# Inputs queued in order of need, first head sums in four column groups, repeated biases and new engine orders in a two-layer attention and expert kernel

## What was changed

- TensorE's list: the zero products between the first pieces (1, 4 and 3) are gone; 18 stay at the start, 4 stand before the first expert. `value:0` and the queries come ahead of `key0:1`; the first scores are made in two pieces instead of four.
- The shift products contract over all 128 rows of a tile that is zero except for row 0, where they had one row.
- `fO` and `fD` become `fS`: a value product for two heads and a ones product for the same two heads go to four different column groups. The two halves' denominators lie in two banks and are inverted apart, 64 rows each.
- The biases `bo`, `bg`, `bv` come from HBM repeated over 128 rows (in `late` and `ctx_w`), in place of products with ones (`wob`, `rows`) and of GpSimd's `bv_wide`; VectorE adds `bv` while it copies the values out.
- The second part of `ctx_w` moves from ScalarE's queue to the third place of SyncE's.
- New orders on TensorE, ScalarE and VectorE, all through the kernel.

```diff
 ORDER = """
-fill:18,3,0 fill:1,6,1 key0:0 xT1:0,0 fill:4,5,2 q:0,0,1 q:0,0,0 key0:1 fA:0,1 fA:0,0 value:0 fA:1,1 fill:3,6,3 fT:0 fA:1,0 fBq:0
-fB:0,0 fT:1 fB:0,1 fD:0,0 fD:0,1 fB:1,0 fO:0,0 fB:1,1 wob:0,0 fD:0,2 xT1:0,1 fD:1,0 fD:1,1 fD:0,3 fO:1,0 fD:1,2 fD:1,3 fO:0,1 fO:1,1
-fO:1,2 fO:0,2 q:0,1,0 fO:0,3 fO:1,3 key1:0 wo:0,0 rows:0 A:0,1 xT2:0,0 value:1 H:0,0,0,0 lg:0,0 H:0,0,0,1 H:0,0,1,0 mT:0,1,0
...
+fill:18,3,0 key0:0 xT1:0,0 value:0 q:0,0,0 q:0,0,1 key0:1 fA:0 fA:1 fT:0 fBq:0 fT:1 fB:0,0 fB:0,1 fB:1,0 fS:0,0 fS:0,1
+fS:0,2 fS:0,3 fS:1,0 xT1:0,1 fS:1,1 fS:1,2 fS:1,3 key1:0 q:0,1,0 wo:0,0 value:1 A:0,1 xT2:0,0 fill:4,6,4
+H:0,0,0,0 lg:0,0 H:0,0,0,1 H:0,0,1,0 mT:0,1,1 mT:0,1,0 Y:0,0,0,0 Y:0,0,0,1 H:0,0,5,0 H:0,0,5,1 B:0,1,0 H:0,0,2,0
...
             sp.dma_start(early_sb[:, :], early).then_inc(in_early, 16)
             sp.dma_start(second_sb[:, :], second).then_inc(in_second, 16)
+            sp.dma_start(ctx_sb[:, CTX0 + P:N_CTX], ctx_w[:, CTX0 + P:N_CTX]).then_inc(in_ctx[1], 16)
             sp.dma_start(late_sb[:, :], late).then_inc(in_late, 16)
...
-                if kind == "rows":
-                    pe.matmul(bank_of(piece)[:, 0:N_ROWS], ones_sb[0:1, :], line_sb[0:1, 0:N_ROWS], start=True, stop=False)
-                    for layer in range(LAYERS):
-                        last = pe.matmul(bank_of(piece)[:, columns(layer)], bv_wide[:, layer, :], attn_weight(layer, "o"),
-                                         start=False, stop=layer == LAYERS - 1)
-                    last.then_inc(attn_full, 1)
...
-                        last = pe.matmul(bank_of(piece)[:, columns(place)], line_sb[0:1, at:at + P],
-                                         line_sb[0:1, L_DELTA + b * P:L_DELTA + (b + 1) * P], start=False, stop=True)
+                        last = pe.matmul(bank_of(piece)[:, columns(place)], line_sb[:, at:at + P],
+                                         line_sb[:, L_DELTA + b * P:L_DELTA + (b + 1) * P], start=False, stop=True)
...
-                elif kind in ("fO", "fD"):
+                elif kind == "fS":
 
                     half, u = piece[1:]
-                    if kind == "fO":
+                    if u == 0:
                         pe.wait_ge(*read_out(("value", 0)))
-                    else:
                         pe.wait_ge(den_w_ready, 1)
...
+                    pe.wait_ge(*read_out(("fB", 1, 0) if half else ("fBq", 0), 4 * (1 - half) + u - u % 2))
+                    for n in range(2):
+                        j = 2 * half + n
                         at = (HG * u + j) * VW
...
+                        pe.matmul(bank[4][quadrant(j), 0:P], v_sb[:, 0, 0, at:at + VW], probs[:, 0, u, columns(j)],
+                                  start=u == 0, stop=u == HG - 1)
+                    for n in range(2):
+                        j = 2 * half + n
+                        last = pe.matmul(bank[5 + half][quadrant((j + 2) % HG), 0:P], den_w[:, u * VW:(u + 1) * VW],
+                                         probs[:, 0, u, columns(j)], start=u == 0, stop=u == HG - 1)
+                    if u == HG - 1:
                         last.then_inc(attn_full, 1)
...
-                elif kind == "wob":
-                    pe.wait_ge(bv_ready, LAYERS)
-                    pe.wait_ge(in_attn_w, 16)
-                    pe.matmul(bank_of(piece)[:, 0:P], bv_wide[:, 0, :], attn_weight(0, "o"), start=True, stop=False)
-                    pe.matmul(bank_of(piece)[:, 0:P], ones_sb[0:1, :], line_sb[0:1, R_BO:R_BO + P], start=False, stop=False)
...
             act.dma_start(ctx_sb[:, 0:CTX0 + P], ctx_w[:, 0:CTX0 + P]).then_inc(in_ctx[0], 16)
-            act.dma_start(line_sb[:, :], lines).then_inc(in_lines, 16)
-            act.dma_start(ctx_sb[:, CTX0 + P:N_CTX], ctx_w[:, CTX0 + P:N_CTX]).then_inc(in_ctx[1], 16)
+            act.wait_ge(line_zeros, 1)
+            act.dma_start(line_sb[0:1, :], lines).then_inc(in_lines, 16)
...
+                if layer:
+                    dve.wait_ge(in_late, 16)
+                bv = late_sb[:, C_BV1:C_BV1 + P] if layer else ctx_sb[:, BV0:BV0 + P]
                 for b in range(NB):
...
+                    ins = dve.tensor_tensor(spread[:, b, :, :].rearrange("p u (j w) -> p u j w", w=VW)[:, :, :, 0:HD],
+                                            bank_of(piece)[:, tokens(b)].rearrange("p (u j e) -> p u j e", u=HG, e=HD),
+                                            bv.rearrange("p (u j e) -> p u j e", u=HG, e=HD), ALU.add)
...
+            def first_denominators(half):
+
+                dve.wait_ge(*full(("fS", half, HG - 1)))
+                sums_at, heads_at = slice(64 * (1 - half), 64 * (2 - half)), slice(64 * half, 64 * (half + 1))
+                dve.reciprocal(rec[heads_at, 0, :], bank[5 + half][sums_at, 0:P]).then_inc(bank_read[5 + half], 1)
+
...
```

More of the change, by code:

```diff
@@ L52 @@
 X_B1 = VALUE0 + P
[L53 to L60, removed]
+BV0 = X_B1 + P
+N_CTX = BV0 + P
+L_DELTA = 0
 L_PLACE = L_DELTA + T
@@ L93 @@
+H:1,1,7,1 Y:1,1,5,1 Y:1,1,6,0 Y:1,1,6,1 Y:1,1,7,0 Y:1,1,7,1
 """
@@ L109, in banks_of @@
         return (6,) if at[0] else (0,)
[L110 to L113, removed]
     if kind == "fill":
         return ()
-    if kind in ("fA", "fB"):
-        pair = tuple(4 * (1 - at[0]) + 2 * at[1] + n for n in range(2))
-        return pair if kind == "fA" or at[0] else pair[1:] if at[1] else ()
+    if kind == "fA" or kind == "fB" and at[0]:
+        return tuple(range(4)) if at[0] else tuple(range(4, 8))
+    if kind == "fB":
+        return () if at[1] else (7,)
     if kind == "fBq":
@@ L151, in unfinished @@
     kind, at = piece[0], piece[1:]
-    if kind in ("fBq", "wob"):
+    if kind == "fBq":
         return True
-    if kind in ("fO", "fD"):
-        return at != (1, HG - 1)
+    if kind == "fS":
+        return at[1] != HG - 1
     if kind in ("O", "D"):
@@ L269, in bank_of @@
         def bank_of(piece):
-            return bank[next(iter(USES[held(piece)]))]
+            return bank[next(iter(USES[piece]))]
         def reading(piece, at=None):
-            return bank_read[at if at is not None else next(iter(USES[held(piece)]))]
+            return bank_read[at if at is not None else next(iter(USES[piece]))]
         def tokens(b):
@@ L381, in run @@
                     return
-                if kind == "rows":
-                    pe.matmul(bank_of(piece)[:, 0:N_ROWS], ones_sb[0:1, :], line_sb[0:1, 0:N_ROWS], start=True, stop=False)
-                    for layer in range(LAYERS):
-                        last = pe.matmul(bank_of(piece)[:, columns(layer)], bv_wide[:, layer, :], attn_weight(layer, "o"),
-                                         start=False, stop=layer == LAYERS - 1)
-                    last.then_inc(attn_full, 1)
-                elif kind == "key0":
+                if kind == "key0":
                     b, = piece[1:]
@@ L429, in run @@
                 elif kind == "fA":
-                    half, pair = piece[1:]
+                    half, = piece[1:]
                     for n in range(2):
@@ L434, in run @@
                     for j in range(2 * half, 2 * half + 2):
-                        for u in range(2 * pair, 2 * pair + 2):
+                        for u in range(HG):
                             last = pe.matmul(bank[4 * (1 - half) + u][:, columns(j % 2)], q_tile[quadrant(u), 0, j, :],
@@ L440, in run @@
                     half, = piece[1:]
-                    for pair in range(2):
-                        pe.wait_ge(*read_out(("fA", half, pair)))
+                    pe.wait_ge(*read_out(("fA", half)))
                     for n in range(2):
@@ L450, in run @@
                 elif kind == "fB":
-                    half, pair = piece[1:]
+                    half, part = piece[1:]
                     pe.wait_ge(*read_out(("fT", half)))
                     if half == 0:
-                        if pair:
+                        if part == 0:
                             pe.matmul(bank[7][:, 0:2 * P], k_tile[quadrant(HG - 1), 0, 0, tokens(0)],
                                       q_tile[quadrant(HG - 1), 0, 0:2, :], start=True, stop=False)
-                        for u in range(2 * pair, 2 * pair + 2):
+                        for u in (HG - 1,) if part else range(HG - 1):
                             last = pe.matmul(bank[4 + u][:, 0:2 * P], k_tile[quadrant(u), 0, 0, tokens(0)],
@@ L542, in run @@
                     pe.wait_ge(*read_out(sums("O", layer, b)))
-                    pe.matmul(bank_of(piece)[:, 0:P], attn_t[:, b, :], attn_weight(layer, "o"), start=(layer, b) != FIRST, stop=True)\
+                    if (layer, b) == FIRST:
+                        pe.wait_ge(in_attn_w, 16)
+                    pe.matmul(bank_of(piece)[:, 0:P], attn_t[:, b, :], attn_weight(layer, "o"), start=True, stop=True)\
                       .then_inc(attn_full, 1)
@@ L609, in late_keys @@
                 ins.then_inc(reading(piece), 1)
-            def rows_everywhere():
-                piece = ("rows", 0)
```

(99 more changed lines are left out.)

131 lines of the change are left out of this document (39 added, 92 removed).

## What the kernel has to compute

```python
x = x + _L0_xcond_ref(_layernorm(x, axis=-1), ctx_1024, ctx_1024, condB_tau[:, None], fside_BxS2_0, ...)
x = x + _L0_ffn_ref(_layernorm(x, axis=-1), L0_ffn_Wg, L0_ffn_W1, L0_ffn_b1, L0_ffn_W2, L0_ffn_b2)
x = x + _L1_xcond_ref(_layernorm(x, axis=-1), ctx_1024, ctx_1024, condB_tau[:, None], fside_BxS2_0, ...)
x = x + _L1_ffn_ref(_layernorm(x, axis=-1), L1_ffn_Wg, L1_ffn_bg, L1_ffn_W1, L1_ffn_b1, L1_ffn_W2, L1_ffn_b2)
# attention
scores = jnp.einsum('blhe,bshe->bhls', qh, kh)
scores = scores * tau[:, None, None, :] + delta[:, None, None, :]
a = jax.nn.softmax(scale * scores, axis=-1)
out = jnp.einsum('bhls,bshd->blhd', a, vh).reshape(B, L, D)
return out @ Wo.T + bo
```

## Where the time went without the edit

| | |
|---|---|
| time, median of 3 | 120.32 us (120.27 to 134.16) |
| profiled execution, its own time | 120.43 us |
| span of the slowest core in it | 118.7 us, 2915 instructions |
| PE, PEld busy | 113.6 us (96%), 98.3 us (83%) |
| DVE, ACT, POOL busy | 59.2, 54.3, 11.8 us |
| chain that ended last | PE 92%, DVE 4% |
| DMA | 9.73 MB; near 330 GB/s until about 33 us, then almost none |
| zero products (L380) | 26, 6.1 us busy |

### Profiler output for the unedited kernel

How to read it: one execution, slowest core, us unless ns; L and a number is a source line. 1 busy time by engine, 2 the same in 40 slices (tenths; PEclk the granted TensorE clock), 3 DMA queues, 4 the chain that set the end, 5 groups by cost and what they waited for, 6 DMA issues and landing times.

```text
span 118.7 us, 2915 instructions; the slowest of 8 cores (107.1 to 118.7 us)
## 1 busy us (share of the span) xinstructions
PE 113.6 (96%) x1102; PEld 98.3 (83%) x1102; DVE 59.2 (50%) x196; ACT 54.3 (46%) x163; POOL 11.8 (10%) x23
## 2 busy tenths in 40 slices
PE   6999999999999999999998999988899999999992
PEld 4767876576778887999997987878798899999991
DVE  5413433000448857755578754768874445822231
ACT  0413222230256562054483439328468964776650
POOL 7305000000010000010010000027000011400000
PEclk9999999999999999999999999999999999999999
DMA  3799999999810000000000000000000000000000
GB/s 95 117 305 305 338 334 322 329 320 351 294 72 3 0 8 0 0 0 3 6 0 0 6 0 0 6 0 0 3 0 6 0 0 6 0 3 6 22 0 22
DMA packets 3503, 9.73 MB, mean 82 GB/s; under 512 B 401, under 2 KB 1313, under 8 KB 3490
## 3 DMA queue, kind: packets, MB, share of 16 engines
q1 hardware_dynamic: 3184, 9.14, 24.3%
q10 hardware_dynamic: 306, 0.40, 1.4%
HBM read 9.41 MB, written 0.13 MB: 80 GB/s over the span
## 4 chain that ended last, share of the span: by engine, by line
PE 92%; DVE 4%; issue 1%; POOL 0%
PE banks L573 24%; PE banks L566 24%; PE banks L380 5%; PE banks L480 4%; PE banks L493 3%; PE banks L508 3%; PE banks L520 3%; PE banks L531 3%; PE banks L436 3%; PE banks L397 2%; DVE q_tile L783 2%; PE banks L463 2%; PE banks L395 2%; PE banks L428 1%; PE banks L458 1%; PE banks L422 1%
## 5 line engine op out<-in xcount | busy, mean ns | idle before, releaser
L683 ACT ACTIVATE hidden<-banks,late_sb 128x128 f32<-128x128 f32 x108 | 31.7, 368 | 25.9 <-PE banks L566 25.6
L566 PE MATMUL banks<-xt,w_sb 128*128 128x128 f32 x256 | 36.8, 280 | 0.0
L573 PE MATMUL banks<-w_sb,hidden 128*128 128x128 f32 x256 | 35.3, 278 | 0.0
L566 PEld LDWEIGHTS banks<-xt,w_sb 128*128 128x128 f32 x256 | 32.3, 192 | 1.1 <-issue 0.8
L573 PEld LDWEIGHTS banks<-w_sb,hidden 128*128 128x128 f32 x256 | 31.5, 192 | 1.0 <-issue 0.6
L340 POOL TENSOR_TENSOR rstd<-var_eps,minus_half 128x1 f32<-128x1 f32 x8 | 4.4, 552 | 87.0 <-DVE var_eps L757 87.0
L947 DVE SCALAR_TENSOR_TENSOR ctx_sb<-banks,gates_wide,ctx_sb 128x128 f32<-128x128 f32 x16 | 5.6, 350 | 8.3 <-PE banks L573 7.8
L947 DVE SCALAR_TENSOR_TENSOR early_sb<-banks,gates_wide,early_sb 128x128 f32<-128x128 f32 x16 | 5.5, 342 | 8.4 <-PE banks L573 8.3
L651 ACT ACTIVATE probs<-banks 128x512 f32<-128x512 f32 x12 | 6.2, 604 | 2.7 <-PE banks L508 2.7
L830 DVE TENSOR_REDUCE max_cols<-banks 128x16 f32<-128x2048 f32 x3 | 6.9, 2293 | 0.9 <-PE banks L493 0.9
L931 DVE TENSOR_SCALAR hidden<-banks,late_sb 128x128 f32<-128x128 f32 x20 | 6.0, 344 | 2.6 <-PE banks L566 2.5
(11 more groups left out here) (119 smaller groups left out, 135.2 us busy)
## 6 DMA issues: line engine op xcount, KB each, us to landing
w_sb<-experts SPq DMA_DIRECT2D x16, 512.0 KB, 14.6
ctx_sb<-ctx_w ACTq DMA_DIRECT2D x2, 192.0 KB, 4.8
attn_w_sb<-attn_w SPq DMA_DIRECT2D x1, 384.0 KB, 7.7
late_sb<-late SPq DMA_DIRECT2D x1, 76.0 KB, 5.9
early_sb<-early SPq DMA_DIRECT2D x1, 73.0 KB, 2.6
second_sb<-second SPq DMA_DIRECT2D x1, 64.0 KB, 2.8
out<-early_sb SPq DMA_DIRECT2D x1, 64.0 KB, 2.0
out<-ctx_sb SPq DMA_DIRECT2D x1, 64.0 KB, 1.6
```

Source lines behind the costliest of these rows:

```text
L566: last = pe.matmul(bank_of(piece)[:, columns(n)], w_sb[:, layer, e, columns(2 * half + n)], xt2[:, b, :], start=True, stop=True)
L573: last = pe.matmul(y_of(layer, b, e), hidden_of(layer, b, e)[:, c, :], w_sb[:, layer, e, FF + c * P:FF + (c + 1) * P], start=c == 0, stop= ...
L683: ins = act.activation(hidden_of(layer, b, e)[:, c, :], bank_of(piece)[:, columns(n)], (ACT.Relu, ACT.Gelu)[layer], bias=late_sb[:, C_B1 + ...
```

## Expected

TensorE's order was taken to bound the kernel, with slow-starting cores setting the time. An undisturbed core near 104, plus 1.7 from span to time and about 1.3, gave 107 us, range 103.5 to 113.5.

## Measured

Change in run time: -11.1%.

The changed kernel takes 106.87 us (median of 4, 106.30 to 107.82) against 120.36 us; the ratio is 0.8889, with a 95% interval of 0.8799 to 0.8979 (taken over the fast executions alone, so it is not exactly the quotient of the medians). The forecast was 107 us. One of the four executions of the kernel before took 134.16 us; nothing on record explains it.

A forecast was written before the change was run, and what follows sets the result against it.

The forecast's parts named there:

- The metric is set by cores that begin slowly: Ahead of element 1's query product: core 7 at the lower clock level loses 11.0 us to core 0.
- Products over all 128 rows without a break bring every core up by 10 us: Keys, values and queries after the 18 zero products: unbroken 128-row work brings every core to the upper level, latest near 10 us.
- Without the spaced zero products, cores may fall back in the score stage, as one did before: Score stage: products may stay at or fall to the lower level, as core 4 did at 115.3 us; forecast then too low.
- An undisturbed core ends near 104 us: Whole kernel on core 0: 3.0 us less work plus about another 1 us, from a span of 107.7 us.
- The four column groups: Packed sums, about 2.6 us in all: four column groups instead of two halve that, saving 1.3 us.
- the bias products: Rows piece gone, 1.3 us, and the first layer's bias products gone, two pairs of about 0.4 us.
- the shorter chain: Chain of batch 0, shortened: together with fewer zero products it gives about another 1 us.
- A late core costs 1 to 3 us instead of 11: Head of the kernel: with the upper level reached by 10 us, a late core loses 1 to 3 us, not 11.
- near 113 us: Kernel time if a late start remains, which would cost some 8 us.

## Looking back

### Why the prediction was right

**The main cause.** The time fell from 120.36 to 106.87 us chiefly because no core now spends the head of the kernel at TensorE's lower clock level. Two parts of the change are enough for it: shift products over all 128 rows, and the second part of `ctx_w` third in SyncE's queue. Put alone into the kernel before they gave 120.13 us (shifts) and 109.6 or 121.8 us by execution (queue); together 108.73 to 109.10 us in all four executions. Of the 13.5 us, that is 11.4 (120.5 us beside that run, less 109.05). The shifts ended the late starts: 6 of 32 cores began late with the queue alone, none with both. The queue ended the falls that the shifts alone showed, 10 of 32 cores. How many of those falls are owed to the way that edit was made is open, since its wait for the zeroed tile also made `ctx_w` arrive later.

**"The metric is set by cores that begin slowly": right.** In 14 executions of the kernel before, 25 of 112 cores were late at 118.6 to 120.1 us and the undisturbed ones took about 107.7; the one execution with none late took 109.86 us. A late core ran its key products 0.73 us from start to start, where the others had 0.42, and came to the upper level only at about 31 us. The Trainium skill, "TensorE: Matmul & The Clock Gate", section "What's actually happening", says that the throttled state is the default and that activity releases it. The traces agree on the start: on all eight cores the zero products began at the lower level, 0.21 us from start to start. But two of the eight, counted as busy almost without a gap, stayed at the lower level up to about 31 us.

**"Products over all 128 rows without a break bring every core up by 10 us": right in the level, wrong in "without a break".** With full-height shifts every core of the profiled execution got up by about 7 us and none of the 32 cores timed was late. With them undone in the changed kernel the time was 113.33 us, and 30 of 32 cores lost 4 us or more: 13 began late, as the prediction had it, and 17 rose and fell again, which it had not tied to the shifts. The break was there: TensorE waited up to 1.61 us between values and queries, for `ctx_w` or for ScalarE, and no core of that execution fell. What the one-row products cost is visible beside the clock: each switch between a product over 128 rows and one over 1 row adds 0.3 us at the lower level (0.73 against 0.43 us) and 0.2 us at the upper (0.42 against 0.22), and the profile counts that time as busy. The Trainium skill, "TensorEngine Tiling (Array Packing)", section "Key Properties", says that changing the tiling mode drains TensorE; a fixed cost at each switch agrees with that. Whether these switches are what keeps the clock down, rather than the low row count of the shift products, was not separated by any run.

**"Without the spaced zero products, cores may fall back in the score stage, as one did before": a real risk, with another cause than was feared.** In the kernel before with full-height shifts, zero products kept, 10 of 32 cores fell. The one that was traced fell in the first scores, with a granted clock of 0.51 in the 2 us from 11 us on, after 2.28 us without a product ahead of them, waiting for `ctx_w`. With the queue changed too, the wait was gone and none of 32 fell. That the wait is the cause rests on this pair of runs and one traced fall. It is not the wait alone: with full height seven cores kept the level after 0.48 to 1.81 us, while with one-row shifts in the changed kernel cores fell after 0.70 and 1.26 us. The core that fell in the kernel before, also with one-row shifts, did so at 10.6 us in the first scores, after a wait of 0.39 us for `ctx_w` at 7.8. The changed kernel itself, whose score stage has no zero products, had two cores of 32 at a clock of 0.984, in the execution that took 107.82 us; the risk there is real but small. The move of the transfer had been read from the diff and has no term in the sum; without it the full-height shifts left the kernel before at 120.13 us.

**"An undisturbed core ends near 104 us": right in total (104.3 us median of 32 cores, from about 107.7), in part by luck, since two terms that were left out nearly cancel.** The four column groups were priced at 1.3 us; with the ones products put back into the column groups of the value products, the sums took 1.2 us longer and the kernel 0.9. Two terms were missing. What the full-height shifts save at each switch was not priced: in the kernel before, they and the new queue together brought undisturbed cores from about 107.7 to 106.6 us. And a loss was not seen: the new order of ScalarE puts the first table load, 1.28 us, between the first transpose and its copy, on which the queries wait. With it put back first the kernel took 105.82 us, so it costs about 1 us (1.05 by the times, 0.85 by the median spans). The remainder of the step from 109.05 to 106.87 us, 2.2 us, is thus 0.9 for the column groups and 1.3 for all else (bias products gone, new orders, the table load's loss within it), which the runs do not divide further. The forecast of 2.1 us for the bias products and 1 us for the shorter chain was therefore not tested term by term, and the closeness of 106.87 us to 107 does not confirm them.

**"A late core costs 1 to 3 us instead of 11": right.** In the profiled execution the core that was up first, before 4.6 us, took 103.9 us; the three that came up last, at 6.6 to 6.9 us, took 104.7 to 105.4. The time stood 1.9 us above the longest span. The price of a late start that would not be cured, "near 113 us", is also what the changed kernel took with one-row shifts (113.33), though 17 of its 30 slowed cores had fallen and not begun late.

### What to carry to other kernels

When the profile of a program on several cores shows one or two spans well above the rest, compare the distance between the same products' starts on a slow and a fast core before anything else: a factor well above one (here 0.73 to 0.42 us, 1.7) with an unremarkable clock column is a core that began at the lower level. Here two things together got all cores out of it and kept them out: products of one height at the start, and a short wait behind them. So it is worth trying to pad a thin product with zeros to the height of its neighbours, and to put the transfer that the next products wait for ahead of those that are needed later. After a reordering, look again at where ScalarE's table load has landed.

### What the runs showed of the hardware that was not expected

- A product over one row between products over 128 rows costs more than its full-height version: 0.42 us from one start to the next against 0.22 at the upper level, 0.73 against 0.43 at the lower.
- The granted clock is reported as 1.000 for cores that ran their first 31 us at half rate; only later falls are recorded (0.926, 0.913).
- The upper level was lost, in the example shown, about 2 us after a wait of 2.28 us had ended, while TensorE was busy again, and was not regained before 31 us. With one-row shifts in the changed kernel it was lost after waits of 0.70 and 1.26 us; with full-height ones it survived waits of up to 1.81 us.
- The same program splits by core: 83 of 112 cores undisturbed, 25 late, 4 fallen, and which cores they are changes from execution to execution.
